# Attention block with one dense chunk in each even step and two blocks of attention in each odd one

## The edit

The 32 dense chunks of a batch (24 of q, k and v, 8 of the output projection) stand in the 32 even steps, one in each, in a new order; before, four projection chunks stood in odd steps (17, 21, 23, 29) and the even steps 44, 50, 54 and 60 had none. In an odd step TensorE does two blocks of attention, and in an even one none, throughout. The group matmuls move from steps 25 and 31 to 21 and 25, and the affine step that follows the second one gets a step of its own, 26. bn_stats moves from odd to even steps, normalise from 40 to 49 to the even steps 34 to 50, with its own list for the high and low parts (42 to 52). VectorE splits a q, k or v chunk two steps after it, that is at the end of an even step, except for the second chunk of k (one step after). The output projection takes the left half of the positions first (parts 0 to 3) and the right half later (parts 4 to 7); so that the right half of pairs 0 and 1 can be written while the projection before still reads `att`, it goes to `att_spare`, and two DMAs move it at step 53, in place of one DMA for the whole of pair 0 at step 33.

```diff
-STATS_STEPS = [1, 3, 5, 7, 9, 11, 13, 15]
-NORMALISE_STEPS = [40, 41, 42, 43, 46, 47, 48, 49]
-X_STEPS = [0, 0, 0, 0, 2, 4, 6, 8, 10, 12, 14, 16, 42, 43, 44, 45]
+STATS_STEPS = [2, 4, 6, 8, 10, 12, 14, 16]
+NORMALISE_STEPS = [34, 36, 38, 40, 46, 48, 50, 50]
+XN_HI_STEPS = [42, 44, 45, 46, 48, 50, 51, 52]
+X_STEPS = [0, 0, 0, 0, 4, 6, 8, 10, 12, 14, 16, 18, 43, 45, 46, 47]
 X_BUFS = 4
+AFFINE_STEP = 26
 QKV = [("q", 0), ("k", 0), ("q", 1), ("k", 1), ("v", 0), ("v", 1)]
...
 def dense_schedule():
-    steps = {1: [0, 2, 4, 6, 8, 10], 2: [16, 18, 20, 22, 24, 26], 3: [32, 34, 36, 38, 40, 42], 4: [46, 48, 52, 56, 58, 62]}
-    out = [(t, kind, pair, part) for pair in steps for t, (kind, part) in zip(steps[pair], QKV)]
-    out += [(t, "p", 0, part) for part, t in enumerate([12, 14, 17, 21, 23, 28, 29, 30])]
-    out += [(t, "g", 0, part) for part, t in enumerate([25, 31])]
-    return sorted(out)
+    order = [("q", 1, 0), ("k", 1, 0), ("q", 1, 1), ("p", 0, 0), ("k", 1, 1), ("p", 0, 1), ("p", 0, 2), ("p", 0, 3),
+             ("v", 1, 0), ("v", 1, 1), ("q", 2, 0), ("k", 2, 0), ("q", 2, 1), ("k", 2, 1), ("v", 2, 0), ("v", 2, 1),
+             ("q", 3, 0), ("k", 3, 0), ("q", 3, 1), ("k", 3, 1), ("v", 3, 0), ("v", 3, 1), ("p", 0, 4), ("p", 0, 5),
+             ("p", 0, 6), ("p", 0, 7), ("q", 4, 0), ("k", 4, 0), ("q", 4, 1), ("k", 4, 1), ("v", 4, 0), ("v", 4, 1)]
+    return sorted([(2 * n, *chunk) for n, chunk in enumerate(order)] + [(21, "g", 0, 0), (25, "g", 0, 1)])
+def split_step(chunk):
+    at, kind, _, part = chunk
+    return at + 1 if (kind, part) == ("k", 1) else at + 2
 def attention_block(nc, x, norm_g, norm_b, qkv_wT, qkv_b, proj_wT, proj_b, out):
...
         recip_rows = sb("recip_rows", [P, HALF])
         att32 = sb("att32", [P, HALF])
         att = sb("att", [P, 2, CT, S], F16)
-        att_first = sb("att_first", [P, 2, S], F16)
+        att_spare = sb("att_spare", [P, 2, 2, HALF], F16)
         resid = sb("resid", [P, 2, HALF])
         out_sb = sb("out_sb", [P, 2, HALF])
         ident = sb("ident", [P, P])
...
             return scores[:, 0, 0:HALF] if part % 2 == 0 else dense[:, :]
-        def proj_place(b, part):
-            if is_batch(b, B):
-                return part % CT, part // CT * HALF
-            return part // 2, part % 2 * HALF
+        def proj_place(part):
+            return part % CT, part // CT * HALF
+        def att_place(half, i):
+            pair, n0 = half // 2, half % 2 * HALF
+            return att_spare[:, i, pair, :] if half in (1, 3) else att[:, i, pair, n0:n0 + HALF]
         block = ctx.enter_context(nc.Block())
...
                             last = split_product(bank[:, s * P:(s + 1) * P], lambda i: xn[:, i, c, k0:k0 + P],
                                                  lambda i: w_qkv[:, i, c, 2 * C + h * P:2 * C + (h + 1) * P], c, CT)
                 elif kind == "p":
-                    o, n0 = proj_place(b, part)
+                    o, n0 = proj_place(part)
                     if part == 0:
-                        pe.wait_ge(att_lo, HB * B - 1 if is_batch(b, B) else HB * b)
-                        pe.wait_ge(att_moved, 16 * b)
+                        pe.wait_ge(att_lo, HB * b - 1)
                         pe.wait_ge(w_ready, len(W_PARTS) + 1)
-                    if is_batch(b, B) and part == CT:
-                        pe.wait_ge(att_lo, HB * B)
+                    if part == CT:
+                        pe.wait_ge(att_lo, HB * b)
+                        pe.wait_ge(att_moved, 32 * b)
                     for c in range(CT):
                         last = split_product(bank, lambda i: w_proj[:, i, c, o * P:(o + 1) * P],
                                              lambda i: att[:, i, c, n0:n0 + HALF], c, CT)
...
                 h = pair % CT
                 act.wait_ge(dense_done, number + 1)
                 if kind == "p":
-                    o, _ = proj_place(b, part)
+                    o, _ = proj_place(part)
                     act.wait_ge(out_free[part % 2], 64 * b - 48 + 16 * (part // 2))
                     nc.scalar.activation(out_sb[:, part % 2, :], bank[:, :], ACT.Identity,
...
                     for i, chunk in dense_of(first, final):
                         if chunk[0] == t:
                             drain_dense(b, dense_base(b) + i, chunk)
-                    if not final and t - 1 in NORMALISE_STEPS:
-                        n = NORMALISE_STEPS.index(t - 1)
+                    if not final and t in XN_HI_STEPS:
+                        n = XN_HI_STEPS.index(t)
                         if n % CT == 0:
                             act.wait_ge(dense_done, dense_base(b) + place_of(first, final, "v", 3, n // CT) + 1)
...
                 dve.wait_ge(gn_done, n0 + 15)
                 nc.vector.tensor_tensor(c_var[:, :], dev2[:, :], mean_var[:, :, 1], ALU.add).then_inc(gn_done, 1)
-            def gn_affine(b, number):
-                n0 = 20 * b + 20
+            def gn_variance(b, number):
                 dve.wait_ge(dense_done, number + 1)
                 nc.vector.tensor_scalar(g_var[:, :], dense[:, 0:CT], EPS, None, ALU.add)\
                     .then_inc(gn_done, 1)
+            def gn_affine(b):
+                n0 = 20 * b + 20
                 dve.wait_ge(rstd_ready, b + 2)
                 nc.vector.tensor_tensor(xn_scale[:, :], rstd[:, :], g_sb[:, :], ALU.mult).then_inc(gn_done, 1)
                 dve.wait_ge(gn_done, n0 + 18)
...
                                         ALU.add).then_inc(att_biased, 1)
             def att_split_hi(b, half, att_read=0):
-                pair, n0 = half // 2, half % 2 * HALF
                 dve.wait_ge(att_biased, HB * b + half + 1)
-                if half == 0 and begun(count := 16 * b):
+                if half == 1 and begun(count := 32 * b):
                     dve.wait_ge(att_moved, count)
                 if begun(att_read):
                     dve.wait_ge(dense_done, att_read)
-                dst = att_first[:, 0, n0:n0 + HALF] if pair == 0 else att[:, 0, pair, n0:n0 + HALF]
-                nc.vector.tensor_copy(dst, att32[:, :]).then_inc(att_hi, 1)
+                nc.vector.tensor_copy(att_place(half, 0), att32[:, :]).then_inc(att_hi, 1)
             def qkv_split_hi(b, chunk):
                 _, kind, pair, part = chunk
...
                         gn_aggregate(c)
                     for bank in range(2):
                         turned_lo(b, t, bank)
-                    if t % 8 in (0, 1) and not (first and t < 16):
+                    if t % 8 in (0, 2) and not (first and t < 16):
                         at_batch, half = (b, t // 8 - 2) if t >= 16 else (b - 1, HB - 2 + t // 8)
                         if t % 8 == 0:
                             bias_att(at_batch, half)
-                        elif t == 33 and not first:
-                            att_split_hi(b, 2, dense_base(b) + place_of(first, final, "p", 0, 7) + 1)
+                        elif half in (0, 5) and t >= 16 and not first:
+                            att_split_hi(b, half, dense_base(b) + place_of(first, final, "p", 0, 3 if half == 0 else 7) + 1)
                         else:
                             att_split_hi(at_batch, half)
+                    if t == 0 and not first:
+                        qkv_split_hi(b - 1, DENSE[-1])
                     for i, chunk in dense_of(first, final):
-                        if chunk[0] + 1 == t and chunk[1] in "qkv":
+                        if chunk[1] in "qkv" and split_step(chunk) == t:
                             qkv_split_hi(b, chunk)
-                    if not final and t in NORMALISE_STEPS:
-                        normalise(b, NORMALISE_STEPS.index(t))
+                    if not final:
+                        for n in [n for n, at in enumerate(NORMALISE_STEPS) if at == t]:
+                            normalise(b, n)
                     if t % 8 == 0 and not (first and t < 8):
                         if t >= 8:
                             invert_sums(b, t // 8 - 1)
...
                         gn_stats(b, STATS_STEPS.index(t))
                     for i, chunk in dense_of(first, final):
                         if chunk[0] == t and chunk[1] == "g":
-                            (gn_mean, gn_affine)[chunk[3]](b, dense_base(b) + i)
+                            (gn_mean, gn_variance)[chunk[3]](b, dense_base(b) + i)
+                    if not final and t == AFFINE_STEP:
+                        gn_affine(b)
                     if first and t == 9:
                         dve.wait_ge(w_hi, len(W_PARTS) + 1)
                         nc.vector.scalar_tensor_tensor(w_proj[:, 1, :, :], w_proj_in, W_SCALE, w_proj[:, 0, :, :],
...
                 gn_aggregate(c)
             dve.wait_ge(small_in, 48)
             gn_mean(-1, 0)
-            gn_affine(-1, 1)
+            gn_variance(-1, 1)
+            gn_affine(-1)
             for n in range(2 * CT):
                 normalise(-1, n)
                 if n in (3, 5, 7):
...
```

(32 more changed lines are left out.)

## What the kernel has to compute

```python
mean = xg.mean(axis=(2, 3), keepdims=True)
var = xg.var(axis=(2, 3), keepdims=True)
xn = ((xg - mean) * jax.lax.rsqrt(var + EPS)).reshape(b, c, s)
xn = xn * norm_g[None, :, None] + norm_b[None, :, None]
qkv = jnp.einsum('oc,bcs->bos', qkv_w, xn) + qkv_b[None, :, None]
q, k, v = jnp.split(qkv, 3, axis=1)          # each (b, 8, 64, 1024)
w = jnp.einsum('bhct,bhcs->bhts', q * scale, k * scale)
w = jax.nn.softmax(w, axis=-1)
a = jnp.einsum('bhts,bhcs->bhct', w, v).reshape(b, c, s)
h = jnp.einsum('oc,bcs->bos', proj_w, a) + proj_b[None, :, None]
return xf + h
```

## Where the time went without the edit

| | before |
|---|---|
| time, median of 3 runs | 3725.39 us (3723.11 to 3725.49) |
| the profiled execution's own time | 3720.82 us |
| its span | 3719.1 us |
| PE busy | 3526.2 us (95%), 39616 matmuls |
| PEld busy | 1953.3 us (53%) |
| DVE busy | 2979.6 us (80%), 4423 instructions |
| ACT busy | 2684.8 us (72%), 4873 instructions |
| POOL busy | 928.6 us (25%), 794 instructions |
| PE waiting for DVE's pT (transposes, L348) | 129.5 us in 183 waits, longest 1.8 us |
| mean granted clock of PE | 0.998 of full speed |

### Its profile

How to read it: one execution, slowest core, us unless ns; L and a number is a source line. 1 busy time by engine, 2 the same in 40 slices (tenths; PEclk the granted TensorE clock), 3 DMA queues, 4 the chain that set the end, 5 groups by cost and what they waited for, 6 DMA issues and landing times.

```text
span 3719.1 us, 104030 instructions
## 1 busy us (share of the span) xinstructions
PE 3526.2 (95%) x39616; PEld 1953.3 (53%) x39616; DVE 2979.6 (80%) x4423; ACT 2684.8 (72%) x4873; POOL 928.6 (25%) x794
## 2 busy tenths in 40 slices
PE   6999999999999999999999999999999999999998
PEld 3555555455555555555555555555555555555553
DVE  7887887878878788787878878788787887878875
ACT  5776776767777677776767767677677776767765
POOL 3122322222222222222222222222222312223121
PEclk9999999999999999999999999999999999999999
DMA  3112122131221212212121121212212122121121
GB/s 111 41 47 80 56 72 62 50 84 47 73 67 53 84 41 76 69 51 80 50 76 58 56 75 53 78 53 56 76 52 81 50 70 67 49 80 53 41 64 58
DMA packets 181658, 236.43 MB, mean 64 GB/s; under 512 B 18304, under 2 KB 104320, under 8 KB 181120
## 3 DMA queue, kind: packets, MB, share of 16 engines
q1 hardware_dynamic: 181120, 229.20, 21.0%
HBM read 136.33 MB, written 34.08 MB: 46 GB/s over the span
## 4 chain that ended last, share of the span: by engine, by line
PE 73%; DVE 14%; issue 8%; ACT 3%; POOL 1%; DVEq 0%; DMA 0%; POOLq 0%; SPq 0%; ACTq 0%
PE dense L262 32%; PE scores L326 14%; PE att_acc L336 13%; PE turned L348 13%; DVE pT L603 7%; DVE neg_max L596 2%; ACT pT L492 2%; DVE x_in L661 1%; PE dense L355 1%; POOL out_sb L781 0%; DVE dev L575 0%; ACT probs L481 0%; DVE dev L577 0%; POOL rstd L787 0%; PE scores L262 0%
## 5 line engine op out<-in xcount | busy, mean ns | idle before, releaser
L596 DVE TENSOR_REDUCE neg_max<-scores 128x1 f32<-128x1024 f32 x1024 | 1248.0, 1219 | 560.0 <-PE scores L326 550.1
L492 ACT ACTIVATE pT<-turned 128x512 f16<-128x512 f32 x2048 | 1111.4, 594 | 636.0 <-PE turned L348 630.9
L603 DVE TENSOR_TENSOR pT<-turned,pT 128x512 f16<-128x512 f32 x2048 | 1308.9, 681 | 54.6 <-ACT pT L492 53.7
L481 ACT ACTIVATE probs<-scores,neg_max 128x1024 f32<-128x1024 f32 x1024 | 1144.3, 1117 | 133.3 <-DVE neg_max L596 128.3
L348 PEld LDWEIGHTS turned<-ident,probs 64*128 64x128 f32 x16384 | 652.5, 139 | 429.3 <-issue 331.3
L326 PE MATMUL scores<-k_nat,q_nat 64*128 64x512 f16 x3072 | 838.1, 380 | 34.4 <-issue 30.0
L326 PE MATMUL scores<-k_swap,q_swap 64*128 64x512 f16 x3072 | 838.1, 380 | 0.0
L348 PE MATMUL turned<-ident,probs 64*128 64x64 f32 x16384 | 697.6, 224 | 131.6 <-DVE pT L603 129.5
L336 PE MATMUL att_acc<-pT,v_sb 128*64 128x512 f16 x6144 | 775.2, 384 | 0.0
L262 PE MATMUL dense<-xn,w_qkv 128*128 128x512 f16 x3048 | 705.7, 381 | 0.0
L262 PEld LDWEIGHTS dense<-xn,w_qkv 128*128 128x128 f16 x3048 | 278.7, 98 | 320.3 <-issue 5.5
(11 more groups left out here) (65 smaller groups left out, 1726.5 us busy)
## 6 DMA issues: line engine op xcount, KB each, us to landing
x_in<-x SPq DMA_DIRECT2D x240, 256.0 KB, 3.0
q_swap<-q_nat SPq DMA_DIRECT2D x128, 256.0 KB, 3.5
recip_rows<-recip_dram SPq DMA_DIRECT2D x256, 128.0 KB, 2.9
resid<-x SPq DMA_DIRECT2D x128, 256.0 KB, 3.1
out<-out_sb SPq DMA_DIRECT2D x128, 256.0 KB, 2.2
k_swap<-k_nat SPq DMA_DIRECT2D x128, 128.0 KB, 2.4
att<-att_first SPq DMA_DIRECT2D x16, 512.0 KB, 3.1
pT<-qkv_wT SPq DMA_DIRECT2D x3, 768.0 KB, 7.8
```

What stands on the lines that cost most here:

```text
L481: nc.scalar.activation(probs[:, t % 2, :], scores[:, t % 2, :], ACT.Exp, bias=neg_max[:, t % 4:t % 4 + 1], accum_out=row_sum[:, t // 8 % 2 ...
L492: nc.scalar.activation(pT[:, t // 8 % 2, 0, :, t % 2, q0:q0 + HD], turned[:, bank, :].rearrange("p (s q) -> p s q", q=HD), ACT.Copy).then_ ...
L596: nc.vector.tensor_reduce(neg_max[:, t % 4:t % 4 + 1], scores[:, t % 2, :], AX.X, ALU.max, negate=True).then_inc(max_ready, 1)
L603: split = nc.vector.tensor_tensor(part[1], turned[:, bank, :].rearrange("p (s q) -> p s q", q=HD), part[0], ALU.subtract)
```

## A guess before measuring

The prediction took TensorE to bound the kernel at 6.81 us a pair where the schedule is even. Winning (10.7 - 2.5) x 15 batches = 123 us gave 3725 - 123 = 3602 us, range 3570 to 3645 us.

## Timing with the edit

Faster: a run takes 1.7% less time than it did.

The kernel after takes 3660.47 us (median of 4 runs, 3658.75 to 3664.07) against 3724.7 us before, a ratio of 0.9829 with a 95% interval of 0.9812 to 0.9846. It is faster by 64 us, about half of the 123 us forecast, and outside the stated range.

What follows compares the result with a forecast made beforehand.

Steps and rivals of the forecast that it cites:

- TensorE bounds a pair with one chunk and two blocks at 6.81 us: In the undisturbed stretch TensorE's chain of waits holds only its matmuls, 6.81 us a pair; 32 pairs make 217.8 us.
- A step costs VectorE 2.78 us even with nothing else in it: In steps without a chunk VectorE needs 2.78 us, more than TensorE; a split (0.41) and normalise (0.54) delay the next maximum.
- About 10.7 us a batch are lost, all to uneven chunks and piled-up work: Loop period 229.1 us against 218.4 undisturbed: about 10.7 us lost at neighbouring chunks, steps without one, and VectorE's piled-up work.
- VectorE has room for its other work in the even steps, and 2.5 us of stalls a batch remain: VectorE has some 2.1 us a pair for other work, most pairs needing about 1; 2.5 us a batch estimated for stalls.
- 218.4: Forecast time in us of a batch of thirty-two undisturbed pairs (217.8) with the two small group matmuls.
- The gain times 15 batches: Gain over the whole kernel: (10.7 - 2.5) x 15 batches = 123 us, all on TensorE's path.
- The strongest way to the other side: Work together in even steps delays the maximum 1.5 us in nine steps, 13.5 us a batch: 3767 us; slower, chance 0.04.

## Afterwards

### Why the kernel is faster, and by half of what was forecast

**The main cause.** The kernel is faster because each pair of steps has the same load. Before, four pairs held two dense chunks and took 9.3 us each, and four held none and took 5.6 to 6.2 us: a step without a chunk takes 2.78 us, though TensorE has less than that to do. The 60.57 us of these eight pairs became 56.20 us. With the chunks spread and VectorE's other work left where it had been, the kernel took 3623.0 us, 101.5 us less than before. Of that, 4.5 us a batch lie in the same eight pairs (14 x 4.5 = 63 us) and 1.5 us a batch in steps 26 and 27 (21 us), where the group mean no longer stands. Another 0.7 us (10 us) lie in steps 32 and 33: before, the affine step stood right behind the group variance of step 31, and VectorE waited there for GpSimd's part of it, with the next tile's maximum queued behind:

```profile
1989.56 0.16 DVE L588 TENSOR_TENSOR xn_scale<-rstd,g_sb 128x4 f32<-128x4 f32 x1 [1.13 <-POOL rstd L787]
```

So about two thirds of the 101.5 us are the chunks' even spread, and some 30 us come from the group statistics, which stand elsewhere now. The other half of the change works against this: moving VectorE's other work to the end of the even steps costs 37.5 us, and the sum is the measured 64 us.

**The step that failed.** The forecast took 10.7 us a batch as lost, left 2.5 us of them for stalls of VectorE (an estimate) and counted the other 8.2 us as won, in 15 batches. The 2.5 us measured 6.1, and only 4.6 us a batch were won. The 6.1 us are 2.8 at the loop's jump back and in the falls of the clock behind it, 1.3 where two short instructions of VectorE met GpSimd, 1.6 where a swap of k stood late in its queue, and 0.3 in step 52. And putting VectorE's other work into the even steps, which the forecast counted among the gains, cost 37.5 us.

**TensorE bounds a pair with one chunk and two blocks at 6.81 us: right.** Eight undisturbed pairs took 54.45 us after and 54.46 us before.

**A step costs VectorE 2.78 us even with nothing else in it: the time is right, but it is not VectorE's alone.** In steps 60 and 61 of the kernel before, which have no chunk, TensorE and VectorE both waited:

```profile
2085.11 0.72 PE L348 MATMUL turned<-ident,probs 64*128 64x64 f32 x16 [0.59 <-DVE pT L603]
```

```profile
2084.88 1.22 DVE L596 TENSOR_REDUCE neg_max<-scores 128x1 f32<-128x1024 f32 x1
2086.47 1.29 DVE L603 TENSOR_TENSOR pT<-turned,pT 128x512 f16<-128x512 f32 x2 [0.36 <-ACT pT L492]
```

Of the 2.78 us of such a step 0.36 are VectorE's wait for ScalarE's high part of the tile just transposed. So a step without a chunk is bounded by the round from TensorE's transposes over ScalarE and VectorE back to TensorE, and not by VectorE's work alone.

**About 10.7 us a batch are lost, all to uneven chunks and piled-up work: the distance is right, its cause only in part.** The batch fell from 229.1 to 224.3 us. But part of the distance has nothing to do with the order of the chunks: it is at the loop's end. There TensorE and VectorE both stand with nothing to wait for that the profile shows, as the timelines of the two engines have it around one jump back of the kernel after:

```profile
1844.50 0.38 PE L332 MATMUL scores<-k_nat,q_nat 64*128 64x512 f16 x1 [2.39 <-issue]
```

```profile
1845.28 0.69 DVE L623 TENSOR_TENSOR att<-att_acc,recip_rows 128x512 f32<-128x512 f32 x1 [2.62 <-issue]
```

Step 63 takes 4.85 us in the mean where a jump follows (13 of the 14 batches in the loop) and 2.77 us where none does. This was in the trace of before too (5.04 us), and the forecast called it the price of uneven chunks. With two batches in each pass of the loop, so 7 jumps fewer and nothing else changed, the kernel took 3639.5 us, 21 us less, 3.0 us for each jump left out. Behind some jumps the granted clock also falls for 3.4 us, and the chunk of step 0 then takes 3.7 to 4.5 us in place of 2.8. One such stretch reads (us, the busy times, then PEclk):

```profile
1619.00:1624.70 5.70, 5.70 (x36) 2.45 (x38) 3.86 (x7) 2.29 (x4) 1.03 (x1) 0.70 0.02 6
```

0.70 over the whole stretch: part of it at 2.4 GHz and part at 1.2, after TensorE had stood idle at the jump. By the record of the clock such a fall followed 2 of the 13 jumps before and 8 after, step 0 rising from 4.19 to 4.87 us in the mean.

What the engines stand for at the jump is, by what follows, most likely their own code. DMA packets of the kind "instruction" in the kernel after (queue, packets, MB, share), in step 63 before a jump, 1840.04 to 1845.16 us:

```profile
q8 instruction: 2, 0.03, 3.0%
q14 instruction: 3, 0.02, 2.8%
```

and in step 63 of the loop's last batch, which no jump follows (3411.02 to 3413.79 us):

```profile
q14 instruction: 1, 0.01, 1.1%
```

At each of the 13 jumps 5 or 6 such packets start in step 63, and none or one in the batches without a jump. Those shown lie between 1840.3 and 1843.5 us, and TensorE goes on at 1844.50. The Trainium skill, "Runtime: NRT & Kernel Launch", section "Instruction fetch mechanics", says that a taken branch to code outside the engine's small window of instructions makes it fetch that code by DMA before it goes on. The trace agrees, with these packets and with two engines that stop at once, only where a jump follows; that each engine waited for its own packets is argued from the times and not shown.

**VectorE has room for its other work in the even steps, and 2.5 us of stalls a batch remain: this failed.** What remained is 224.5 - 218.4 = 6.1 us in the mean batch: 1.93 at step 63 and 0.87 at step 0 for the loop's end, 1.33 at step 27, 1.28 at step 61, 0.31 at step 29, and 0.29 at step 52. The room in microseconds was there; what was missed is what runs beside it.

- Step 27. The affine step is three instructions on 128x4 elements. VectorE and POOL in the kernel after:

```profile
1713.56 0.15 DVE L595 TENSOR_TENSOR xn_scale<-rstd,g_sb 128x4 f32<-128x4 f32 x1
1713.74 1.16 DVE L597 TENSOR_TENSOR mean_scaled<-g_mean,xn_scale 128x4 f32<-128x4 f32 x1
1714.94 1.08 DVE L599 TENSOR_TENSOR xn_shift<-b_sb,mean_scaled 128x4 f32<-128x4 f32 x1
1715.94 1.21 DVE L603 TENSOR_REDUCE neg_max<-scores 128x1 f32<-128x1024 f32 x1
```

```profile
1713.72 1.16 POOL L775 TENSOR_TENSOR q_nat<-qkv,q_nat 128x512 f16<-128x512 f32 x1 [2.56 <-DVE q_nat L659]
1714.84 1.15 POOL L785 TENSOR_TENSOR att_spare<-att,att_spare 128x512 f16<-128x512 f32 x1
```

Each of VectorE's two long instructions starts within 0.1 us of one of POOL's and ends with it, at 1714.90 and 1716.02 us. The late split of q, in the same step as the attention's, put two such operations of POOL exactly there. With q, k and v split a step earlier one of the two stayed long and the kernel took 3631.7 us, 28.8 us less. Not all of that is this step's: step 27 gave 1.23 us a batch, 17 us in the loop, and step 0, with 4 falls of the clock in place of 8, gave 7 us. With the affine step moved to step 28, where POOL does nothing, both took 0.16 us. The Trainium skill, "SBUF — State Buffer", section "Who interferes with whom", states that a VectorE instruction with two inputs in SBUF contends with a GpSimd instruction that reads SBUF, and that the ports they share are an exclusive lock. The trace agrees, with 1.16 us in place of 0.16. VectorE's larger subtractions with one input in PSUM (pT) show nothing of the kind: they took 0.68 us at the median both in the 397 that met an instruction of POOL and in the 1651 that didn't. The kernel before had the same collision at its group mean, with 1.15 and 1.08 us, so this is a loss that stayed, not a new one.

- Steps 61 and 29. The swap of k is what the scores of the next pair of heads wait for. The chunks' new order sets the swap of k for the pairs of heads 2 and 4 in steps 28 and 60, where the sync engine first sends the reciprocal rows out and waits for them to come back. The chain of waits of the kernel after, in order of time:

```profile
1828.18 1.88 DMA recip_dram<-recip_turned
...
1830.08 0.63 SPq L914
...
1830.75 1.03 SPq L914
...
1831.89 0.61 SPq L877
...
1832.54 2.67 DMA k_swap<-k_nat
1835.21 0.14 issue
1835.35 0.82 PE scores L332 x6
```

GpSimd had the low part of k ready at 1829.34 us (1828.19 + 1.15), but the swap left the queue at 1831.89 and landed at 1835.21, and the scores of step 62 waited for it. With the swap sent first, that wait was gone and the kernel took 3649.0 us, 11.4 us less.

- The waits hide each other. The affine step moved alone gave 4.6 us (not clear of the noise), the swap moved alone 11.4, both together 33.2: when the affine step no longer held TensorE in step 27, the swap held it in step 29 (3.08 us became 4.18, and 2.77 with both edits). Part of the surplus is the clock, which fell behind 8 jumps with the swap alone, 10 with the affine step alone and 5 with both. And with the swap first, 0.73 us of the 1.28 us won in step 61 was lost again at the loop's end, in step 63. So the time that a step is too long by is not what taking its cause away gives back.

**The gain times 15 batches: 14 in the loop, and less than nothing in the two outside it.** The loop's 14 batches each gained 3.6 us less than forecast, 50 us. Of the two batches outside it the last became 4.5 us shorter and the first, which has no projection, 6.6 us longer, so together they lost 2.1 us where one batch was counted with 8.2 us won: the other 10 us, or nearly so, of the 58 us by which the forecast missed. In the first batch the pairs 0+1 with a dip of the clock (8.0 us against 6.7), 28+29 and 30+31 with chunks that weren't there before (6.9 and 6.8 against 5.6) and 60+61 (8.7 against 5.6: a chunk and the late swap) are among those that are longer; others are shorter.

**The strongest way to the other side**, VectorE's piled-up work holding TensorE by 1.5 us in each of nine steps a batch: it did not come. The even steps that scale and bias a half (8, 16, 24, 32, 40, 48, 56) take 4.0 to 4.1 us, as others do. What piles up there is absorbed.

**What stays open.** Why a jump costs more when TensorE comes to it earlier (step 63 grew from 4.70 to 5.43 us with the swap of k first). Why the granted clock fell behind 8 jumps in the kernel after and 2 in the one before: it fell behind 8 with the swap first, 10 with the affine step moved, 5 with both, 4 with q, k and v split a step earlier and 2 with all of the other work put back, and nothing here separates the causes. With q, k and v split earlier, putting bn_stats, normalise and the attention's split back too gave another 8.7 us; these weren't taken apart. No run moved the group statistics or the copy `att_spare` alone, so that their share of the 101.5 us is read from the steps in which the time fell.

### What to carry to other kernels

Where one engine bounds one kind of step and another the next, spreading the big pieces evenly pays: a pair with two chunks costs its full sum, and one with none doesn't fall below the round through the other engines. Placing the other engines' work needs more than a free length of time: look at what GpSimd does at that moment, and at what stands ahead of a transfer in its queue. Before forecasting that a period shrinks to its undisturbed part, take what the loop's jump costs out of the distance, and undo suspects in pairs, since one wait can cover the next.

### What the runs showed of the hardware

- A VectorE tensor_tensor on 128x4 floats took 0.16 us alone and 1.04 to 1.16 us when it met a GpSimd tensor_tensor on 128x512; it ended when GpSimd's did. With one input in PSUM, on 128x512, it took 0.68 us either way.
- The jump back of a loop with 64 steps in its body cost TensorE about 2 us and, with the falls of the granted clock behind it, 3.0 us a jump. At each jump 5 or 6 DMA packets of instructions were under way in the kernel after, and none or one at the same place without a jump.
- After a jump the clock fell to half for 3.4 us in some batches and not in others of the same kernel (behind 8 of 13 jumps after), and a 12-matmul chunk took up to 4.45 us in place of 2.76. TensorE had stood idle for 1.9 to 2.4 us at each of the 13 jumps.
